# TensorE's other work moved to a head's switch and spread over the heads, and score tiles seeded with the mask bank by bank

**Profiler page.** The page is one execution under the profiler, slowest core; times in us unless marked ns, Lnnn a source line. Parts: engine busy times, 40 slices in busy tenths (PEclk is TensorE's granted clock), DMA queues, the critical chain, the costliest instruction groups (busy, mean ns, idle before and its releaser), DMA issues.

```text
span 911.2 us, 12886 instructions
## 1 busy us (share of the span) xinstructions
PE 734.2 (81%) x4355; PEld 259.3 (28%) x4355; DVE 529.4 (58%) x1308; ACT 671.4 (74%) x795; POOL 187.2 (21%) x164
## 2 busy tenths in 40 slices
PE   0367617889889888999989889999889888998944
PEld 0043301232222222333223224333233112322334
DVE  8776566464544376756874676567943323465264
ACT  1488726778878888888877788887768878888811
POOL 0306642003333120033251020123630000020011
PEclk9987757899999999999999999999999999999986
DMA  5539549973777775536776655377666555555201
GB/s 145 124 115 369 186 120 351 268 207 110 208 225 223 191 204 159 162 117 182 225 220 215 186 176 166 115 206 210 194 183 221 174 162 164 177 172 156 75 1 50
DMA packets 56068, 162.10 MB, mean 178 GB/s; under 512 B 14120, under 2 KB 24496, under 8 KB 45578
## 3 DMA queue, kind: packets, MB, share of 16 engines
q1 hardware_dynamic: 51740, 154.36, 55.6%
q0 software_dynamic: 1808, 5.94, 2.1%
q10 hardware_dynamic: 2446, 0.89, 0.5%
HBM read 117.87 MB, written 43.29 MB: 177 GB/s over the span
## 4 chain that ended last, share of the span: by engine, by line
PE 50%; DVE 16%; DMA 11%; ACT 9%; issue 9%; SPq 3%; POOL 1%; ACTq 0%; DVEq 0%; POOLq 0%
PE S_PS L1523 20%; PE O_PS L1537 17%; DVE S_PS L1159 8%; ACT BIG L693 8%; DMA BIG<-shift_rows 6%; PE R_PS L1546 3%; PE F_PS L1428 3%; PE F_PS L1423 2%; DMA PART<-trig_parts 2%; PE P_PS L1428 1%; DMA k_parts<-PART 1%; SPq L331 1%; SPq L334 1%; PE P_PS L1461 1%; PE S_PS L1703 1%
## 5 line engine op out<-in xcount | busy, mean ns | idle before, releaser
L693 ACT ACTIVATE BIG<-S_PS 128x1024 f32<-128x1024 f32 x512 | 508.6, 1023 | 148.5 <-PE S_PS L1523 143.9
L1523 PE MATMUL S_PS<-BIG 98*128 98x512 bf16 x1024 | 305.1, 391 | 77.5 <-DVE S_PS L1159 45.8
L1537 PE MATMUL O_PS<-BIG,VX 128*9 128x512 f32 x2048 | 271.3, 603 | 0.9 <-issue 0.9
L1159 DVE COPY S_PS<-BIG 128x1024 f32<-128x1024 f32 x128 | 152.0, 1223 | 150.9 <-ACT BIG L693 149.4
L1523 PEld LDWEIGHTS S_PS<-BIG 98*128 98x128 bf16 x1024 | 74.8, 98 | 341.3 <-ACT BIG L693 129.2
L1172 DVE RECIPROCAL RD<-R_PS 128x16 f32<-128x16 f32 x64 | 16.4, 257 | 128.8 <-PE R_PS L1546 128.3
L544 POOL TENSOR_TENSOR XDT<-PART 128x512 bf16<-128x512 f32 x24 | 26.5, 1104 | 258.9 <-ACT PART L661 258.9
L1537 PEld LDWEIGHTS O_PS<-BIG,VX 128*9 128x9 f32 x2048 | 30.9, 88 | 112.8 <-issue 98.3
L521 POOL TENSOR_TENSOR BIG<-BIG,BFH 128x512 f32<-128x512 f32 x16 | 21.9, 1400 | 187.0 <-DVE BIG L991 134.4
L521 POOL TENSOR_TENSOR X<-X,BFH 128x512 f32<-128x512 f32 x16 | 26.0, 1652 | 151.0 <-DVE BIG L991 76.0
L553 POOL TENSOR_TENSOR PART<-PART 128x512 f32<-128x512 f32 x32 | 37.1, 1158 | 69.3 <-DVE PART L1062 68.9
(11 more groups left out here) (190 smaller groups left out, 744.1 us busy)
## 6 DMA issues: line engine op xcount, KB each, us to landing
BIG<-ln_masks SPq DMA_DIRECT2D x62, 1024.0 KB, 6.6
ln_masks<-BIG SPq DMA_DIRECT2D x16, 1024.0 KB, 7.7
BIG<-q_parts SPq DMA_DIRECT2D x63, 192.0 KB
BIG<-k_parts SPq DMA_DIRECT2D x63, 144.0 KB
BIG<-q_parts SPq DMA_DIRECT2D x63, 128.0 KB
q_parts<-PART SPq DMA_DIRECT2D x9, 768.0 KB, 3.8
k_parts<-PART SPq DMA_DIRECT2D x18, 384.0 KB, 4.4
BIG<-k_parts SPq DMA_DIRECT2D x63, 96.0 KB
```

Of the source, the lines that this page charges most:

```text
L693: act.activation(E[:, m % 2, j, 2 * pair:2 * pair + 2, :], S_PS[:, pair, :, :], ACT.Exp, scale=LOG_WEIGHT)\
L1159: ve.tensor_copy(S_PS[:, pair, :, :], LNM[:, slot, 2 * pair:2 * pair + 2, :]).then_inc(s["seeded"], 1)
L1523: mm = pe.matmul(S_PS[:, pair, i, :], KT[0:ALL_ROWS, slot, K_COL[j], 128 * kb:128 * kb + 128], QT[0:ALL_ROWS, slot, j, :], start=False, st ...
L1537: mm = pe.matmul(O_PS[32 * j:32 * j + HD + 1, :], VX[:, slot_of(n), j, kb, h, :], E[:, m % 2, j, kb, :], start=kb == 0, stop=kb == T - 1)
```

**Old kernel.**

- time, median of 3: 915.6 us
- profiled execution: time, span: 913.18 us, 911.2 us
- last exponential (start): 863.0 us
- busy: TensorE, ScalarE, VectorE, GpSimd: 734.2 (81%), 671.4 (74%), 529.4 (58%), 187.2 us (21%)
- chain that ended last: PE 50%, DVE 16%, DMA 11%, ACT 9%, issue 9%
- score products, weighted products (PE busy): 305.1 us in 1024, 271.3 us in 2048
- exponentials (ACT busy), seeds (DVE busy): 508.6 us in 512, 152.0 us in 128

**Task.**

```python
x = L0_attn_x                                          # (16, 512, 128) f32
x = x + 0.5 * ffn(layernorm(x), weight, bias)
x = x + attn(layernorm(x), ...)
x = x + 0.5 * ffn(layernorm(x), weight, bias)

# attn: 16 heads of 8
scores = jnp.einsum('bhqd,bhkd->bhqk', Q, K) / sqrt(8)
scores = scores + 0.3 * jnp.log(mask + 1e-06)[None]     # mask: (16, 512, 512), from phase and position
attn = jax.nn.softmax(scores, axis=-1)
out = jnp.einsum('bhqk,bhkd->bhqd', attn, V)            # heads joined, then
return out @ Wo + bo

# ffn: xq, xs = _mx_quantize(x2); wq, ws = _mx_quantize(w2)   (blocks of 32, FP6 e2m3 grid)
out = (xq * xs) @ (wq * ws).T + bias
```

**Modification.** The seed of a head's score tiles is split from two passes over a pair of banks into four over one bank, and each score product of the first sequence waits for its own bank's seed. `turn_o` of head m-2 and its normalization go from ticks 4 and 5 to tick 1, the turn ahead of that tick's score products; TensorE's other work of a tick goes ahead of the score products in ticks 0 and 1 (before: tick 0 alone), and behind them in the rest. On VectorE the other work of a tick goes ahead of a seed. The tables of ticks are new: the first feed-forward layer of groups 2 and 3 is worked two groups ahead, in halves (LATE), and the projections' chains (CHAINS, SECOND) and the output part (LAST) have ticks of their own for each group. DMA stores follow the new ticks; the first layer of groups 2 and 3 uses one bank and one buffer in place of two in turn.

```diff
--- before
+++ after
+++ after.py
@@ -73,20 +73,43 @@
 GROUP_SIZE = {g: list(OUT_GROUP.values()).count(g) for g in "abcdefg"}
 
 
-FIRST = dict(stats_ve=(0, 2, 4, 8), centre_ve=9, lnexp_act=10, rstd_ve=12, reduce_ve=16, scales_ve=18,
-             to_grid_ve=20, from_grid_ve=24, turn_pe=(28, 30, 36, 38), xd_copy_act=(29, 31, 37, 39),
-             ffn_pe=(32, 34, 40, 42), add_ve=(33, 36, 41, 44), lnexp1_act=(39, 48), rstd1_ve=(40, 49),
-             norm_ve=(42, 58, 74, 90))
-
-CHAIN = (48, 64, 80, 96)
-SECOND = dict(turn_pe=0, xnt_act=1, q_pe=4, q_act=5, k_pe=8, k_act=9, v_pe=12, v_ve=13, hi_q_ve=8, mid_q_ve=10,
-              hi_k_ve=11, mid_k_ve=13, norms_k_pe=14, k_top_ve=16, norms_q_pe=18, sq_ve=19, sqrt_act=21,
-              row_ve=24, turn_bound_pe=26, bound_act=27)
-
-LAST = dict(turn_pe=(50, 58, 66, 74), at_act=(51, 59, 67, 75), out_pe=(54, 62, 70, 78), add_ve=(57, 65, 73, 81),
-            centre_ve=83, lnexp_act=84, rstd_ve=88, reduce_ve=89, scales_ve=92, to_grid_ve=96, from_grid_ve=99,
-            turn_xd_pe=(104, 110, 116, 122), xd_copy_act=(105, 111, 117, 123), ffn_pe=(108, 114, 120, 126),
-            add_ffn_ve=(109, 115, 121, 127))
+
+
+FIRST = dict(stats_ve=(0, 2, 4, 8), centre_ve=9, lnexp_act=10, rstd_ve=12, reduce_ve=14, scales_ve=16,
+             to_grid_ve=17, from_grid_ve=19, turn_pe=(22, 24, 28, 32), xd_copy_act=(22, 24, 28, 32),
+             ffn_pe=(24, 27, 31, 35), add_ve=(25, 28, 32, 36), stats1_ve=(27, 29, 33, 37), lnexp1_act=(31, 39),
+             rstd1_ve=(33, 41), norm_ve=(41, 57, 73, 89))
+
+
+LATE = ((dict(stats_ve=(50, 52), lnexp_act=54, rstd_ve=60, centre_ve=64, reduce_ve=66, scales_ve=68, to_grid_ve=72,
+              from_grid_ve=74, turn_pe=(82, 90), xd_copy_act=(82, 90), ffn_pe=(84, 92), add_ve=(85, 93),
+              stats1_ve=(88, 96), lnexp1_act=98, rstd1_ve=99),
+         dict(stats_ve=(82, 83), lnexp_act=87, rstd_ve=91, centre_ve=97, reduce_ve=98, scales_ve=101, to_grid_ve=104,
+              from_grid_ve=106, turn_pe=(110, 118), xd_copy_act=(110, 118), ffn_pe=(112, 120), add_ve=(113, 121),
+              stats1_ve=(114, 122), lnexp1_act=124, rstd1_ve=125)),
+        (dict(stats_ve=(26, 28), lnexp_act=30, rstd_ve=32, centre_ve=33, reduce_ve=34, scales_ve=36, to_grid_ve=41,
+              from_grid_ve=44, turn_pe=(50, 58), xd_copy_act=(50, 58), ffn_pe=(52, 60), add_ve=(53, 61),
+              stats1_ve=(57, 66), lnexp1_act=69, rstd1_ve=73),
+         dict(stats_ve=(76, 81), lnexp_act=83, rstd_ve=84, centre_ve=90, reduce_ve=91, scales_ve=92, to_grid_ve=97,
+              from_grid_ve=98, turn_pe=(110, 118), xd_copy_act=(110, 118), ffn_pe=(112, 120), add_ve=(113, 121),
+              stats1_ve=(114, 122), lnexp1_act=124, rstd1_ve=125)))
+
+CHAINS = ((43, 59, 75, 91), (3, 27, 51, 75), (3, 27, 51, 75), ())
+APART = dict(norm_ve=-2, turn_pe=0, xnt_act=1, q_pe=5, q_act=5, hi_q_ve=6, mid_q_ve=9, k_pe=13, k_act=13, hi_k_ve=14,
+             mid_k_ve=18, norms_k_pe=17, k_top_ve=17, norms_q_pe=19, sq_ve=19, sqrt_act=20, v_pe=21, v_ve=22,
+             row_ve=23, turn_bound_pe=25, bound_act=26)
+CLOSE = APART | dict(k_pe=9, k_act=9, hi_k_ve=10, mid_k_ve=14, v_pe=13, v_ve=14)
+SECOND = (CLOSE, APART, APART, {})
+
+AMID = dict(turn_pe=(10, 18, 26, 34), at_act=(10, 18, 26, 34), out_pe=(12, 20, 28, 36), add_ve=(13, 21, 29, 37),
+            stats_ve=(16, 24, 32, 40), lnexp_act=42, centre_ve=49, rstd_ve=50, reduce_ve=56, scales_ve=58,
+            to_grid_ve=64, from_grid_ve=72, turn_xd_pe=(75, 82, 90, 98), xd_copy_act=(75, 82, 90, 98),
+            ffn_pe=(77, 84, 92, 100), add_ffn_ve=(77, 85, 93, 101))
+ALONE = dict(turn_pe=(14, 22, 30, 38), at_act=(14, 22, 30, 38), out_pe=(16, 24, 32, 40), add_ve=(17, 25, 33, 41),
+             stats_ve=(18, 26, 34, 42), lnexp_act=44, centre_ve=48, rstd_ve=49, reduce_ve=50, scales_ve=53,
+             to_grid_ve=56, from_grid_ve=58, turn_xd_pe=(62, 70, 78, 86), xd_copy_act=(62, 70, 78, 86),
+             ffn_pe=(64, 72, 80, 88), add_ffn_ve=(65, 73, 81, 89))
+LAST = ({}, AMID, AMID, ALONE)
 
 
...
         def first_bank(n, j):
-            return (P_PS, F_PS)[j % 2]
+            return F_PS if n in (2, 3) else (P_PS, F_PS)[j % 2]
+
+        def first_turned(n, j):
+            return XDT[1] if n in (2, 3) else XDT[j % 2]
 
...
                 rows = "p j t n -> p (j t) n"
@@ -1156,7 +1208,8 @@
                 else:
                     ve.wait_ge(s["ln_mask"], MASK_ORDER.index(head_of(m)) + 1)
                     ve.wait_ge(s["sigmoids"], 2 * HALF_TILES)
-                ve.tensor_copy(S_PS[:, pair, :, :], LNM[:, slot, 2 * pair:2 * pair + 2, :]).then_inc(s["seeded"], 1)
+                for i in range(2):
+                    ve.tensor_copy(S_PS[:, pair, i, :], LNM[:, slot, 2 * pair + i, :]).then_inc(s["seeded"], 1)
 
             def o_norm(m):
@@ -1182,82 +1235,116 @@
                 xj = x_of(n)[:, j, :, :]
                 TT(xj, epilogue_bank(n, j)[:, :].rearrange("p (t n) -> p t n", t=T), xj, ALU.add)\
                     .then_inc(s["x_after"], 1)
-                ve.wait_ge(s["x_after"], g + 1)
+
+            def stats2(n, j):
+                ve.wait_ge(s["x_after"], n * QB + j + 1)
                 stats(n, 2, j)
 
             def attention(q):
-                before, after = q > 0, q < NQ - 1
                 for tick in range(TICKS):
-                    h, k = tick // STEPS, tick % STEPS
-                    m = q * NH + h
+                    k = tick % STEPS
+                    m = q * NH + tick // STEPS
+                    if k == 1 and m >= 2:
+                        o_norm(m - 2)
+                    background(q, tick)
                     if k >= STEPS - 2 and m + 1 < NQ * NH:
                         seed(m + 1, k - STEPS + 2)
-                    if k == 5 and m >= 2:
-                        o_norm(m - 2)
-                    if after:
-                        n = q + 1
-                        if tick in FIRST["stats_ve"]:
-                            stats0(n, FIRST["stats_ve"].index(tick))
-                        if tick == FIRST["centre_ve"]:
-                            centre(n, 0)
-                        if tick == FIRST["rstd_ve"]:
-                            rstd(n, 0, 0)
-                        if tick == FIRST["reduce_ve"]:
-                            block_tops(n, 0)
-                        if tick == FIRST["scales_ve"]:
-                            block_scales(n, 0)
-                        if tick == FIRST["to_grid_ve"]:
-                            to_grid(n, 0)
-                        if tick == FIRST["from_grid_ve"]:
-                            from_grid(n, 0)
-                        if tick in FIRST["add_ve"]:
-                            j = FIRST["add_ve"].index(tick)
+
+            def background(q, tick):
+                if q == 0:
+                    if tick in FIRST["stats_ve"]:
+                        stats0(1, FIRST["stats_ve"].index(tick))
+                    if tick == FIRST["centre_ve"]:
+                        centre(1, 0)
...
+                if q < len(LATE):
+                    for e, at in enumerate(LATE[q]):
+                        n = q + 2
+                        if tick in at["stats_ve"]:
+                            stats0(n, 2 * e + at["stats_ve"].index(tick))
...
@@ -1514,12 +1605,12 @@
                 if k == 0:
                     pe.wait_ge(s[stack_name(m)], K_LOADS * (m // 2 + m % 2) if m else K_LOADS)
                     pe.wait_ge(s["ones_set"], 1)
-                if j == 0:
-                    pe.wait_ge(s["seeded"], 2 * m + pair + 1)
-                else:
+                if j:
                     pe.wait_ge(s["e_ready"], STEPS * m + k - 1)
                 for i in range(2):
                     kb = 2 * pair + i
+                    if j == 0:
+                        pe.wait_ge(s["seeded"], T * m + kb + 1)
                     mm = pe.matmul(S_PS[:, pair, i, :], KT[0:ALL_ROWS, slot, K_COL[j], 128 * kb:128 * kb + 128],
                                    QT[0:ALL_ROWS, slot, j, :], start=False, stop=True, skip_group_check=True)
                 mm.then_inc(s["s_ready"], 1)
...
+                if q < len(LATE):
+                    for e, at in enumerate(LATE[q]):
+                        if tick in at["turn_pe"]:
+                            turn_xd0(q + 2, 2 * e + at["turn_pe"].index(tick))
+                        if tick in at["ffn_pe"]:
+                            ffn0(q + 2, 2 * e + at["ffn_pe"].index(tick))
...
             def attention(q):
                 for tick in range(TICKS):
                     h, k = tick // STEPS, tick % STEPS
                     m = q * NH + h
-                    if k == 0:
+                    if k < 2:
 
                         background(q, tick)
+                    if k == 1 and m >= 2:
+
+                        c = CHAINS[q]
+                        done = len([a for a in c if a + SECOND[q]["norms_q_pe"] <= tick])
```

(218 more changed lines are left out.)

127 lines of the change are left out of this document (41 added, 86 removed).

**Forecast.** From about 180 to 863 us TensorE and ScalarE were taken to share the bound. The turn's 0.35 us in 62 heads gave 22 us, the rest nothing: 915.6 less 22 is about 894 us, between 878 and 915.

**Outcome.** The kernel now needs 4.1% less time.

| | before | after |
|---|---|---|
| time, median | 915.8 us | 878.38 us (877.91 to 878.98, 4 runs) |
| ratio | 1 | 0.9586 (95% interval 0.9562 to 0.961) |
| profiled execution: time, span | 913.18 us, 911.2 us | 877.97 us, 876.0 us |

The account below looks back on a forecast made before the run.

Parts of the forecast that it names:

- the cause that the prediction named: At each head's switch TensorE stands idle until the next head's seeds are done; these waits come to 42.7 us.
- the split of the seeds: Seeding bank by bank at a head's switch: at most 0.1 us a head, with four passes ending 0.2 to 0.4 us later.
- The turn and the other work at the switch: The 0.60 us turn moves into the wait for the second pair's seed: 0.35 us won, 22 us for 62 heads.
- The levelling: Levelling work over heads: whatever it adds was counted as offset by new waits on copies ahead of a product.
- The way to the slower side: VectorE passes up to 2.29 us hold seeds 0.6 us in 48 heads: 29 us, ending near 930 us; slower 0.15.

**Why the time fell by 37 us where 22 us was forecast.**

The direction was right, and so was the cause that the prediction named, TensorE idle at a head's switch until VectorE has seeded the next score tiles with the mask. The sum was too small: it left the split of the seeds at nothing and did not see a second wait, and the term that it did count came out for reasons that were only in part its own. The main cause is idle time of TensorE in the heads that went: 31.9 us of waiting for seeds (44.2 to 12.3 us) and 17.1 us of waiting for the shift rows, the last two rows of the next head's query stack (to nothing). From the first to the last exponential the time fell by 36.9 us (727.9 to 691.0), TensorE's idle time there by 43.0 us, and its busy time rose by 6.1 us.

By the ratios to the kernel before, each step on top of the one ahead of it: the DMA stores moved later 0.9882, with the turn and the other products at the switch 0.9666, with the new tables, the stores where these put them and VectorE's other work ahead of a seed 0.9733, with the seeds by banks, which is the kernel after, 0.9586.

**The turn and the other work at the switch: 22 us forecast, 21.7 us measured, in part by luck.** The prediction counted 0.35 us a head for the turn of a finished head's output, a product of 0.60 us that moves into the wait for the seeds. With the stores out of the way, putting the turn and TensorE's other products at the switch took the old kernel from 902.14 to 880.47 us, 0.34 us for each of 64 heads on average. But in quiet heads, which have the turn and no other product to move, it gave 0.19 us (9.96 to 9.77 us from head to head), and with only the turn put back in mid-head the kernel after lost 0.18 us in each of them (9.68 to 9.86 us; 892.96 us in all, 14.6 us more). So the turn's own term was about half of what was counted, some 11 us for 62 heads (an estimate from these heads). The rest lies in heads with other products and in a clock that stood at half for 6.8 us in place of 13.7 us behind 156 us; how it divides was not tried. Nor does the edit stand alone: without the later stores it gave about 1.2% (902.35 us), since the wait for shift rows grew from 17.1 to 24.0 us.

**Not in the prediction: the shift rows.** It read only the line of the waits that carries seeds. The line below it says that TensorE also waited 17.1 us for the shift rows, the last load of a head's stack. SyncE issues the loads and stores of one queue in its program's order, and a store that waits for its data holds up every load behind it. In the kernel before, stores of two batches met in one head, and SyncE waited 79.2 us for their data between 156 and 830 us; at the end of the set-up, four mask stores stood between the first stack's loads and those of the heads after. Moving those issues alone, the stores one head later and one mask store in place of the four, took the old kernel to 902.14 us, 1.2% (0.65 to 1.7%), about 11 us; SyncE then waited 8.9 us for such data and TensorE no longer for shift rows. The kernel after still lets SyncE wait for the data of its stores, 112.0 us between 156 and 830 us, but the two kinds of store stand in different heads there, and the shift rows came in time. The greatest part of the 11 us lies at the third head, ahead of all moved stores but those of the masks: 16.44 us before, and 10.02 us with the issues moved. Its rows before:

```profile
158.29 0.64 SPq L344 DMA_DIRECT2D BIG<-shift_rows  x1
...
161.42 1.89 PE L1523 MATMUL S_PS<-BIG 98*128 98x512 bf16 x4 [5.84 <-DMA BIG<-shift_rows]
```

The rows were asked for at 158.29 us, and the four products that waited for them took 1.89 us, where four took 1.04 us in other heads: the clock stood at half from 159.5 to 166.3 us.

**The step that failed in the sum: the split of the seeds, counted as nothing.** The prediction bounded it by 0.1 us a head from passes of 0.69 us each and took none of it into the sum. It measured 8.5 us by the medians (1.5% by the ratios), 0.13 us a head: with pairs again the kernel after took 886.85 us, and its quiet heads 9.83 us in place of 9.68 us. Four passes in a row took 2.47 us, 0.62 us each, not 0.69 us, and the first exponential began 0.22 us sooner.

**The levelling, counted as offset by new waits: no gain is shown.** The new tables spread the work of the other stages over the heads. The old tables with the moved issues, the work at the switch and paired seeds have a ratio of 0.9666 (0.9611 to 0.9721); the new tables with the work at the switch and paired seeds have 0.9733 (0.9693 to 0.9774). The intervals overlap, and if anything the old tables are ahead. The time of each group of heads, worked out from the timelines as the distance between ScalarE's copies of finished outputs, one at the start of each head from the third on (us; a group of four sequences goes through 16 heads, 16 such copies):

```
                                            group 1   group 2   group 3   group 4 (15 heads)
before                                       185.8     188.9     186.6     151.8
old tables, issues moved                     175.0     186.4     187.8     151.8
old tables, issues moved, switch             170.1     181.1     180.7     146.5
new tables, switch, paired seeds             184.0     179.3     174.4     148.8
after (the same, seeds by banks)             179.6     177.4     172.6     146.5
```

The tables took work out of groups 2 and 3, and groups 2 and 3 got 8.1 us shorter by it (third line to fourth), but group 1 got 13.9 us longer and group 4 2.3 us. A part of the 13.9 us may lie in the clock: that profile has TensorE at half clock from 158 to 165 us; but the kernel after, whose clock did not fall there, still has 179.6 us. What the tables would bring with the old order on VectorE was not tried, and a kernel with the old tables, moved issues, switch and seeds by banks was not tried either; by the separate ratios it would be near 0.952 (0.9666 x 0.9586 / 0.9733), an estimate.

**The way to the slower side did happen, at one head.** The prediction feared VectorE's passes ahead of a seed, 0.6 us more of waiting in each of 48 heads. (Its price for this does not add up: 29 us lost and the gain left in 14 heads, 5 us, make about 940 us, not 930.) In group 4 of the kernel after, one head took 13.76 us where its neighbours took 9.54 to 10.02 us. The timeline there:

```profile
732.11 4.97 POOL L549 TENSOR_TENSOR BIG<-BIG,BFH 128x512 f32<-128x512 f32 x4 [104.88 <-DVE BIG L1043]
...
733.45 1.19 DVE L1017 SCALAR_TENSOR_TENSOR RS<-RS,VE 128x16 f32<-128x16 f32 x1
...
734.67 1.20 DVE L1018 SCALAR_TENSOR_TENSOR RS<-RS 128x16 f32<-128x16 f32 x1
...
735.90 2.29 DVE L1053 TENSOR_REDUCE SC<-BIG 128x64 f32<-128x2048 f32 x1
...
739.61 2.47 DVE L1212 COPY S_PS<-BIG 128x512 f32<-128x512 f32 x4
...
740.45 1.11 PE L1614 MATMUL S_PS<-BIG 98*128 98x512 bf16 x2 [3.09 <-DVE S_PS L1212]
```

The old head's seventh exponential was done at about 737.0 us, yet the seeds began at 739.61, behind a pass of 2.29 us and five small ones, and TensorE lost 3.09 us. The pass of 2.29 us itself came late, behind two small ones that took 1.19 and 1.20 us beside GpSimd and 0.17 us elsewhere. Then TensorE's clock fell too (stretch and its length, busy time of PE, PEld, DVE, ACT, POOL, then the granted clock, DMA share, GB/s):

```profile
738.00:740.00 2.00, 0.00 (x0) 0.00 (x0) 1.83 (x7) 0.50 (x1) 0.00 (x0) 1.00 0.69 156
740.00:742.00 2.00, 1.55 (x6) 1.03 (x7) 2.00 (x5) 0.40 (x1) 0.00 (x0) 0.61 0.31 111
742.00:744.00 2.00, 2.00 (x12) 0.42 (x11) 2.00 (x3) 1.32 (x2) 0.00 (x0) 0.54 0.38 70
744.00:746.00 2.00, 2.00 (x20) 0.43 (x12) 1.97 (x5) 1.21 (x2) 0.00 (x0) 1.00 1.00 418
```

From 740.4 to 743.9 us, after the 3.09 us of idle time, the granted clock stood at half, 1.2 in place of 2.4 GHz. The Trainium skill, "TensorE: Matmul & The Clock Gate", Part 1, says that the engine's clock is gated by how busy it has lately been; the trace agrees. The price forecast for 48 heads did not come up: over the whole stretch the wait for seeds fell.

**The clock, not in the prediction.** From 156 us to the last head the kernel before stood at half clock for 17.1 us in four stretches and the kernel after for 3.4 us in one. Since four score products took 1.89 us at half clock and 1.04 us at full, this is worth about 6 of the 37 us, an estimate from one profiled execution of each. It is hardly a cause of its own, as each of the four stretches began during or right after waits that the change made rarer; no run keeps it apart from them.

**What to carry to other kernels.**

Read every line of the waits of the engine that bounds the stage, not only the one that the change names: the second line here was worth about a quarter of the gain (1.2 of 4.1%), and the edit aimed at the first line gave about half its worth until the second was gone. Work that the bounding engine has to do anyway is best put where it waits for another engine; here that gave back 0.18 us of a 0.60 us product in heads without other work, and 0.34 us a head on average together with the other products moved. On a queue that issues in program order, put a store that may wait for its data behind the loads that the next stage needs, and keep long passes out of the place ahead of a short one that another engine waits for.

**What the runs showed of the hardware.**

Small VectorE passes are dear while GpSimd runs. Two kinds of pass over 128x8 or 128x16 combine two operands in SBUF; in the trace before, all 24 of them that met no GpSimd pass took 0.17 or 0.18 us, and nine of the ten that met one took 1.02 to 1.21 us. Two like them took 1.19 and 1.20 us in the head that lost 3.09 us in the kernel after, while GpSimd added a bias for 4.97 us. The Trainium skill, "SBUF — State Buffer", section "SBUF: two separate sides", says that a VectorE operation with two inputs in SBUF and a GpSimd operation that reads SBUF lock a port against each other for a whole instruction; the trace agrees, since each of the two took about as long as one GpSimd pass (4.97 us for four).

Passes of VectorE from SBUF into PSUM overlap when they follow on each other: one of 128x512 shows 0.69 us, and four in a row 2.47 us, each starting about 0.6 us after the one ahead of it.

TensorE's clock fell to half during or after waits in the heads more than once: in the kernel before in four stretches of about 3.4 to 7 us, the longest with the 5.84 us wait at the third head, the other three right after a switch with waits of 1.06 and about 0.45 us; in the kernel after in one, behind the 3.09 us wait. Of 15 switches in the kernel before with a wait of 1.06 us it fell after three.
